# Selecting a core's own rows on TensorE: sixteen-column products beside the transpositions, and column tiles for the residual

## The chip, the cores and the metric

The kernel runs on the 8 cores of one Trainium2 chip. Each core has a tensor engine (TensorE, PE in the profile), a vector engine (VectorE, DVE), a scalar engine (ScalarE, ACT), GpSimd (POOL) and a queue engine for transfers (SyncE, SP). The cores don't talk to each other: each computes what it needs of the first layer for all 1024 tokens, and of the second layer the output rows of its own 128 tokens. Core c owns the tokens c, c + 8, c + 16 and so on. The metric is the device time in microseconds (us) of the slowest core.

## What is computed

```python
x  = L0_attn_x                              # (1, 1024, 256), fp32
xn = layernorm(x)
s  = attention_16_heads_of_16(xn)           # causal, rope, biases
g  = silu(quantised_swiglu(xn))             # hidden 704
x  = x + s * g
xn = layernorm(x)
q  = rope(xn @ Wq)                          # 16 heads of 128, own rows only
k, v = rope(xn @ Wk), xn @ Wv               # 4 heads of 128, all rows
s  = causal_attention(q, k, v) @ Wo
logits = xn @ Wr.T                          # router over 8 experts
w  = softmax(logits), only the two largest kept
g  = silu(sum_e w[e] * expert_e(xn) + shared(xn))
x  = x + s * g
```

Queries, router, experts and the last sum are needed for a core's own rows alone. The change is about how these rows are taken out of what all rows share: once the layer-normed rows in transposed form (`xoT`, 2 blocks of 128 features by 128 own tokens), and once the untransposed rows of `x` for the last sum.

## The kernel before

The program is a row of blocks, each with a hand-written order for every engine; semaphores tie them. `norm_project0` and `attention0` are layer 0's attention, `out0_project1` holds layer 0's feed-forward, the second layer norm, keys and values, the router and the gated feed-forward of layer 1, and `attention1` is layer 1's attention with the last sum. Tokens lie in 8 tiles t of 128 (NT = 8); a tile holds 16 own tokens of each core (`ROWS_T`).

In `out0_project1` TensorE's order around the change is a loop over the tiles: `key_value(t)` (12 products of 512 columns for keys and values), `norm_transposed(t + 2)` (two transpositions of the normed tile into the bank `N[t % 2]`, L832), and `to_tp("K", t - 2)` (four transpositions of rotated keys, L872). Then come `logits` (L880), `gate_up1(0)` to `gate_up1(4)` (L893) with the last two key transpositions between, the queries (L901) and the down product (L910). `key_value(t)` writes two banks that alternate with t, so it waits for VectorE's rotation of tile t - 2. `gate_up1(2)` waits for the first experts' hidden values, which need the router's weights.

ScalarE copies the transposed tile out of the bank, rounded (`norm_hi`, L990); VectorE subtracts this from the bank (`norm_lo`, L1166), and the two parts `xn_hi` and `xn_lo` feed the key products. VectorE also rotates the keys (`rope_k`, three terms, L1179 to L1185), and GpSimd adds the terms.

The transposed own rows are made by VectorE in `pick`. A column of a token belongs to core n if its number is n modulo 8. For each n in turn the strided columns are multiplied by a mask (`small["pick"]`, 1 for this core and 0 for the others) and added up, for `xn_hi` and `xn_lo` apart: 16 steps for tokens of tiles 0 to 3 (spread behind the rotations of tiles 2 and 3), 16 for tiles 4 to 7, and one sum of both parts (L1271), which sets `xo_done`. The rotations of tiles 6 and 7 and then the router's steps (from L1286) stand behind it in VectorE's queue.

In `attention1` TensorE's order is a list of steps: scores of unit u (L1385, then the mask L1387), one product of `own_rows` in steps 1 to 8 (L1392), transpositions of the probabilities (L1404), products with the values (L1417) and output products (L1430). `own_rows(t)` multiplies `sel[:, t, :]` (128 tokens by 128 own rows, ones where a token is an own row) with tile t of `x`, all eight into one accumulation in `Y`. ScalarE copies `Y` out in a later step.

`sel` and the weights of layer 1 are loaded in `load_layer1` and `load_queries1`; `w1["waits"]` is the wait for all of them.

Of the kernel before, what the change touches and what calls it, by code (L numbers as in the profile page):

```python
# [677 lines left out]
def out0_project1(nc, att, w0, w1, s_down, sc, x0, s_tok, xn_hi, xn_lo, x_tok, xn_tok, ident, small, kT, v, qT, gate):  # L678
# [24 lines left out]
    with Scope(nc) as s:  # L703
# [10 lines left out]
        xo = [s.sb(f"b1_xo_{n}", [P, NK, P], F32) for n in ("hi", "lo")]  # L714
# [35 lines left out]
        pick_done, xo_done = [s.sem(f"b1_pick_{n}") for n in ("hi", "lo")], s.sem("b1_xo_done")  # L750
# [15 lines left out]
        with nc.Block() as block:  # L766
# [9 lines left out]
            def _(pe):  # L776
# [49 lines left out]
                def norm_transposed(t):  # L826
                    pe.wait_ge(norm_done, t + 1)
                    if t >= 2:

                        pe.wait_ge(lo_done, t - 1)  # L830
                    for k in range(NK):
                        last = pe.transpose(N[t % 2][:, k * P:k * P + P], xn_tok[:, t, k * P:k * P + P], ident[:, :])  # L832
                    last.then_inc(xT_ready, 1)
# [42 lines left out]
                def logits():  # L876

                    pe.wait_ge(xo_done, 1)
# [53 lines left out]
                for sem, value in w1["waits"]:  # L932

                    pe.wait_ge(sem, value)
# [24 lines left out]
            def _(act):  # L959
# [32 lines left out]

                def values(t):
# [39 lines left out]
                for t in range(NT):  # L1033
                    values(t)
                    if t + 2 < NT:
                        norm_hi(t + 2)
                    if t == 1:
                        deviation(1)
# [52 lines left out]
            def _(dve):  # L1091
# [102 lines left out]
                def pick(c, steps):  # L1194

                    own = slice(c * P // NC, (c + 1) * P // NC)
                    for n in steps:
                        for part, src in enumerate((xn_hi, xn_lo)):
                            cols = f32(src[:, :, :]).rearrange("p k (r c) -> p k r c", c=CORES)[:, :, own, n]
                            if n == 0:  # L1200

                                dve.wait_ge(lo_done, TH * (c + 1))
                                step = dve.tensor_scalar(xo[part][:, :, own], cols, small["pick"][:, 0:1], None, ALU.mult)
                            else:

                                dve.wait_ge(pick_done[part], CORES * c + n)
                                step = dve.scalar_tensor_tensor(xo[part][:, :, own], cols, small["pick"][:, n:n + 1],
                                                                xo[part][:, :, own], ALU.mult, ALU.add)
                            step.then_inc(pick_done[part], 1)
# [525 lines left out]
```

## Time and profile before

| | before |
|---|---|
| median of 3 runs | 421.35 us (419.8 to 431.1) |
| the profiled execution's own time | 420.19 us |
| its span, slowest core (core 5) | 418.6 us; the cores from 414.3 to 418.6 |
| TensorE busy | 356.2 us, 85% of the span |
| VectorE busy | 257.6 us, 62% |
| ScalarE busy | 190.9 us, 46% |
| GpSimd busy | 73.3 us, 18% |

All rows are of core 5. The span counts from its first to its last instruction; the execution's own time has 1.6 us more. Busy shares are averages over stages that are bound by different engines, so they say little about one stage. In the timelines a row is a run of equal instructions: its start, the time to the end of the last one, the engine, the line of the kernel, the operation, what it writes and reads, the shape and the count; what stands in brackets is the idle time ahead of it and who ended it. [...] In the names `second` is the layer-normed tile, `m_bank` any of the eight banks of `out0_project1`, `b_xoT` the transposed own rows, `a_Y` the bank of the residual rows.

### The profile page before, as it was taken

How to read it: one execution, taken by the hardware profiler on the slowest of the kernel's cores; microseconds unless marked ns; L12 is line 12 of the kernel's file. 1: busy time of each engine (PE TensorE's matmuls, PEld its weight loads, DVE VectorE, ACT ScalarE, POOL GpSimd, SP SyncE). 2: the span in 40 equal slices, each digit the busy share in tenths (PEclk: the TensorE clock that was granted, in tenths of full speed). 3: DMA queues.
4: the chain of work that ended last, by engine and by line, in shares of the span. 5: the costliest groups of instructions: out<-in, count | busy, mean ns of one | idle time of the engine just before them, and what ended most of it. 6: DMA issues, size and time to landing. Idle time of an engine off the chain costs nothing. (4 is left out here: it accounts for less than half of the span.)

```text
span 418.6 us, 7974 instructions; the slowest of 8 cores (414.3 to 418.6 us)
## 1 busy us (share of the span) xinstructions
PE 356.2 (85%) x2446; PEld 252.4 (60%) x2446; DVE 257.6 (62%) x509; ACT 190.9 (46%) x371; POOL 73.3 (18%) x108
## 2 busy tenths in 40 slices
PE   0286898799999999997867899998696899799996
PEld 0166797576366365462437778877475557466665
DVE  2769754993877878771016773658799532576540
ACT  0334764023766766768834343454232422444430
POOL 2258680000000000000000530203212213000000
PEclk9997999655999999999998999999799999999999
DMA  6700000000000000000009997000000000600000
GB/s 155 180 16 0 3 2 0 4 0 3 4 2 3 4 2 4 2 3 3 1 2 271 329 342 244 1 2 1 1 2 1 2 0 0 204 0 2 0 2 13
DMA packets 6296, 18.88 MB, mean 45 GB/s; under 512 B 1264, under 2 KB 3568, under 8 KB 5488
## 3 DMA queue, kind: packets, MB, share of 16 engines
q1 hardware_dynamic: 6256, 18.37, 14.5%
q8 instruction: 22, 0.36, 0.3%
q14 instruction: 18, 0.15, 0.1%
HBM read 18.11 MB, written 0.13 MB: 44 GB/s over the span
## 5 line engine op out<-in xcount | busy, mean ns | idle before, releaser
L654 DVE TENSOR_REDUCE a_part<-v_raw 128x4 f32<-128x512 f32 (+1 forms) x94 | 56.3, 631 | 10.4 <-PE v_raw L521 6.7
L609 ACT ACTIVATE a_prob<-v_raw 128x512 f32<-128x512 f32 (+1 forms) x89 | 46.1, 547 | 31.2 <-PE v_raw L543 22.9
L654 DVE TENSOR_REDUCE a_part<-a_ring 128x4 f32<-128x512 f32 (+1 forms) x66 | 39.7, 626 | 15.1 <-PE a_ring L521 14.3
L609 ACT ACTIVATE a_prob<-a_ring 128x512 f32<-128x512 f32 (+1 forms) x71 | 38.5, 568 | 22.9 <-PE a_ring L543 18.5
L513 PE MATMUL v_raw<-kz,qz 64*128 64x512 f32 (+3 forms) x113 | 43.9, 459 | 1.1 <-ACT vz L598 1.0
L563 PE MATMUL a_O<-a_prob,vz 128*32 128x512 f32 (+3 forms) x384 | 41.0, 515 | 3.8 <-ACT a_prob L609 3.7
L535 PE MATMUL v_raw<-qz,kz 64*128 64x512 f32 (+3 forms) x103 | 39.0, 435 | 1.4 <-DVE a_part L654 1.3
L535 PE MATMUL a_ring<-qz,kz 64*128 64x512 f32 (+3 forms) x89 | 32.5, 428 | 0.2 <-DVE a_part L654 0.2
L513 PE MATMUL a_ring<-kz,qz 64*128 64x512 f32 (+3 forms) x79 | 31.6, 460 | 0.4 <-PEq L159 0.3
L513 PEld LDWEIGHTS v_raw<-kz,qz 64*128 64x128 f32 x113 | 21.9, 211 | 16.6 <-issue 15.8
L1483 DVE TENSOR_REDUCE a_neg_max<-a_S 128x1 f32<-128x256 f32 (+3 forms) x16 | 13.2, 823 | 20.2 <-PE a_S L1387 20.2
L535 PEld LDWEIGHTS v_raw<-qz,kz 64*128 64x128 f32 x103 | 18.8, 196 | 8.0 <-issue 7.2
L1080 POOL TENSOR_TENSOR b_rot<-b_t 128x512 f32<-128x512 f32 x12 | 15.6, 1303 | 45.1 <-DVE b_t L1185 45.1
L1458 ACT ACTIVATE a_prob<-a_S,a_neg_max 128x256 f32<-128x256 f32 (+3 forms) x16 | 12.7, 794 | 22.8 <-DVE a_neg_max L1483 21.1
L637 POOL CAST a_neg_parts<-a_neg 128x8 fp32r<-128x8 f32 x16 | 2.6, 189 | 116.0 <-DVE a_neg L664 116.0
L1385 PE MATMUL a_S<-kT,qT 128*128 128x512 f32 (+1 forms) x48 | 20.0, 526 | 2.9 <-ACT a_prob L1458 1.9
L513 PEld LDWEIGHTS a_ring<-kz,qz 64*128 64x128 f32 x79 | 16.3, 213 | 9.9 <-issue 9.2
L1417 PE MATMUL a_O<-a_pT,first 128*128 128x512 f32 (+3 forms) x64 | 20.0, 436 | 0.7 <-DVE a_pT L1498 0.7
L176 PE MATMUL p_tp<-ident,second 128*128 128x128 f32 x16 | 4.3, 424 | 18.4 <-DVE second L259 18.4
L535 PEld LDWEIGHTS a_ring<-qz,kz 64*128 64x128 f32 x89 | 15.9, 194 | 5.9 <-issue 5.8
L81 PE MATMUL m_bank<-xn_hi,f_w_hi 128*128 128x512 f32 x48 | 18.8, 392 | 0.0
L81 PE MATMUL m_bank<-xn_lo,f_w_hi 128*128 128x512 f32 x48 | 18.8, 392 | 0.0
(232 smaller groups left out, 954.0 us busy)
## 6 DMA issues: line engine op xcount, KB each, us to landing
wf<-in_wf SPq DMA_DIRECT2D x6, 384.0 KB, 6.4
wq<-in_wq SPq DMA_DIRECT2D x1, 2048.0 KB, 29.7
a_wo<-in_wo SPq DMA_DIRECT2D x1, 2048.0 KB, 9.8
wd<-in_wd SPq DMA_DIRECT2D x1, 1792.0 KB, 25.4
wg<-in_wg SPq DMA_DIRECT2D x1, 1760.0 KB, 16.5
wu<-in_wu SPq DMA_DIRECT2D x1, 1760.0 KB, 21.3
first<-in_x_tok SPq DMA_DIRECT2D x4, 256.0 KB, 5.8
x_tok<-in_wkv SPq DMA_DIRECT2D x1, 1024.0 KB, 12.4
```

What stands on the lines that cost most here:

```text
L81: last = pe.matmul(out, a, b, start=start and n == 0, stop=stop and n == 3 * len(terms) - 1, skip_group_check=not check)
L176: last = pe.transpose(tp[b][:, at:at + P], xn_tok[:, t, k * P:k * P + P], ident[:, :])
L513: last = pe.matmul(bank[:, at:at + w], qz[rows, i // QBLOCKS, pair, i % QBLOCKS * P:i % QBLOCKS * P + P], kz[rows, pair, k:k + w], start=T ...
L535: last = pe.matmul(bank[:, at:at + w], kz[rows, pair, j * P:j * P + P], qz[rows, q // HALF, pair, q % HALF:q % HALF + w], start=True, stop ...
L563: last = pe.matmul(O[32 * hh:32 * hh + 32, q - c * HALF:q - c * HALF + w], vz[:, j, HG * g + hh, :], prob[:, quad % RING, hh, at:at + w], ...
L609: act.activation(prob[:, n // HG % RING, hh, 0:w], bank_of(("E", n))[:, 0:w], ACT.Exp).then_inc(exp_done, 1)
L654: dve.tensor_reduce(part[:, c, g % 2, by_side(hh), slot:slot + w // P], bank_of(("S", step))[:, 0:w].rearrange("p (b x) -> p b x", x=P), AX.X,
L1080: pool.tensor_tensor(rot[:, r % 2, :], t1[:, r % 2, :], t2[:, r % 2, :], ALU.add).then_inc(rot_done, 1)
L1385: pe.matmul(S[u % 2][:, at:to], qT[:, g, a, :, :].rearrange("p h i -> p (h i)"), kT[:, g, at:to], start=True, stop=to != n)
L1417: last = pe.matmul(O[:, a * P:QB * P], v[:, j, g * DH1:g * DH1 + DH1], pT[g % 2][:, j, a:QB, :].rearrange("p a c -> p (a c)"), start=j == ...
L1458: act.activation(prob[:, u % RP, 0:n], S[u % 2][:, 0:n], ACT.Exp, bias=neg_max[:, u:u + 1], accum_out=sums[:, u:u + 1]).then_inc(exp_done, 1)
L1483: dve.tensor_reduce(neg_max[:, u:u + 1], S[u % 2][:, 0:length(u)], AX.X, ALU.max, negate=True)\
```

## The change

The transposed own rows come from TensorE. Beside each transposition of a normed tile, with the same 128x128 block as the loaded operand, there is a product with the tile's 16 columns of `sel`; it writes 16 columns of the free half of the bank `N[t % 2]`. The even tiles' columns gather in one bank, the odd tiles' in the other. ScalarE copies them into `xoT` in two pairs of small copies (`own_columns`), behind the transposed tile 7 and behind the values of tile 6, each when VectorE's subtraction of the last tile in that bank is done. VectorE's picks and their sum are gone. The wait for all weights moves, on TensorE, from ahead of `logits` to ahead of the first transposition.

The residual rows are made in two steps instead of eight. The own rows of two neighbouring tiles are 32 rows of the result, so a product with 32 columns of `sel` writes 32 partitions of `Y`: four such products, on four column tiles of TensorE, cover the even tiles in step 1, and four the odd tiles in step 2.

```diff
                 def norm_transposed(t):
                     pe.wait_ge(norm_done, t + 1)
+                    if t == 0:
+
+                        for sem, value in w1["waits"]:
+                            pe.wait_ge(sem, value)
                     if t >= 2:
 
                         pe.wait_ge(lo_done, t - 1)
+                    own = slice(t * ROWS_T, t * ROWS_T + ROWS_T)
                     for k in range(NK):
-                        last = pe.transpose(N[t % 2][:, k * P:k * P + P], xn_tok[:, t, k * P:k * P + P], ident[:, :])
+                        pe.transpose(N[t % 2][:, k * P:k * P + P], xn_tok[:, t, k * P:k * P + P], ident[:, :])
+                        last = pe.matmul(N[t % 2][:, D + k * ROWS + own.start:D + k * ROWS + own.stop],
+                                         xn_tok[:, t, k * P:k * P + P], w1["sel"][:, t, own], start=True, stop=True)
                     last.then_inc(xT_ready, 1)
...
                 def logits():
 
-                    pe.wait_ge(xo_done, 1)
+                    pe.wait_ge(xo_done, 2)
...
-                for sem, value in w1["waits"]:
-
-                    pe.wait_ge(sem, value)
                 logits()
...
+                def own_columns(odd):
+
+                    act.wait_ge(lo_done, NT - 1 + odd)
+                    tiles = lambda x: x.rearrange("p k (a b i) -> p k a b i", b=2, i=ROWS_T)[:, :, :, odd, :]
+                    for k in range(NK):
+                        last = act.activation(tiles(xoT[:, :, :])[:, k, :, :], tiles(N[odd][:, D:2 * D].rearrange("p (k r) -> p k r", k=NK))[:, k, :, :],
+                                              ACT.Copy)
+                    last.then_inc(xo_done, 1)
...
                         norm_hi(t + 2)
+                    if t + 3 in (NT, NT + 1):
+                        own_columns(t + 3 - NT)
...
                     rope_k(t - 2)
-                    if t < NT - 2:
-                        pick(0, range((t - TH) * CORES // 2, (t - TH + 1) * CORES // 2))
-                pick(1, range(CORES))
-                for done in pick_done:
-                    dve.wait_ge(done, NC * CORES)
-                dve.tensor_tensor(xoT[:, :, :], xo[0][:, :, :], xo[1][:, :, :], ALU.add).then_inc(xo_done, 1)
                 for t in (NT - 2, NT - 1):
                     rope_k(t)
...
-                def own_rows(t):
-
-                    pe.matmul(Y[:, 0:D], sel[:, t, :], x_tok[:, t, :], start=t == 0, stop=t == NT - 1)\
-                        .then_inc(own_ready, 1)
+                def own_rows(second):
+
+                    for n in range(NT // 2):
+                        t, rows = 2 * n + second, slice(2 * ROWS_T * n, 2 * ROWS_T * (n + 1))
+                        pe.matmul(Y[rows, 0:D], sel[:, t, rows], x_tok[:, t, :], start=second == 0, stop=second == 1)\
+                            .then_inc(own_ready, 1)
...
-                    if 1 <= step < NT + 1:
+                    if step in (1, 2):
                         own_rows(step - 1)
```

The order of three places follows, before and after (an x at a row's end is a count).

On VectorE, behind the rotation of the keys of tile 5, the program had this at the end of the picks and up to the router's first step (`b_t` are the terms of the rotation, `m_sm` the router's maximum):

```order
L1207 SCALAR_TENSOR_TENSOR b_xo_lo<-xn_lo,pick,b_xo_lo 128x2x64
L1271 TENSOR_TENSOR b_xoT<-b_xo_hi,b_xo_lo 128x256
L1179 TENSOR_TENSOR b_t<-m_bank,rope_k 128x512
L1183 TENSOR_TENSOR b_t<-m_bank,rope_k 128x4x64
L1185 TENSOR_TENSOR b_t<-m_bank,rope_k 128x4x64
L1179 TENSOR_TENSOR b_t<-m_bank,rope_k 128x512
L1183 TENSOR_TENSOR b_t<-m_bank,rope_k 128x4x64
L1185 TENSOR_TENSOR b_t<-m_bank,rope_k 128x4x64
L1286 TENSOR_REDUCE m_sm<-m_bank 128x1
```

and has this now, from the subtraction of tile 7 on:

```order
L1181 TENSOR_TENSOR xn_lo<-m_bank,xn_hi 128x2x128
L1194 TENSOR_TENSOR b_t<-m_bank,rope_k 128x512
L1198 TENSOR_TENSOR b_t<-m_bank,rope_k 128x4x64
L1200 TENSOR_TENSOR b_t<-m_bank,rope_k 128x4x64
L1194 TENSOR_TENSOR b_t<-m_bank,rope_k 128x512
L1198 TENSOR_TENSOR b_t<-m_bank,rope_k 128x4x64
L1200 TENSOR_TENSOR b_t<-m_bank,rope_k 128x4x64
L1194 TENSOR_TENSOR b_t<-m_bank,rope_k 128x512
L1198 TENSOR_TENSOR b_t<-m_bank,rope_k 128x4x64
L1200 TENSOR_TENSOR b_t<-m_bank,rope_k 128x4x64
L1278 TENSOR_REDUCE m_sm<-m_bank 128x1
```

The three rotations of tiles 5, 6 and 7 follow each other, with no pick between them and no sum.

On TensorE, at the transposition of tile 5, between the key and value products of two tiles, the program had this (`b_rot` are the rotated keys):

```order
L81 MATMUL m_bank<-wkv_hi,xn_lo 128x512
L832 MATMUL m_bank<-ident,second 128x128 x2
L872 MATMUL m_bank<-ident,b_rot 128x128 x4
L81 MATMUL m_bank<-wkv_hi,xn_hi 128x512
L81 MATMUL m_bank<-wkv_lo,xn_hi 128x512
```

and has this now:

```order
L81 MATMUL m_bank<-wkv_hi,xn_lo 128x512
L837 MATMUL m_bank<-ident,second 128x128
L838 MATMUL m_bank<-sel,second 128x16
L837 MATMUL m_bank<-ident,second 128x128
L838 MATMUL m_bank<-sel,second 128x16
L879 MATMUL m_bank<-ident,b_rot 128x128 x4
L81 MATMUL m_bank<-wkv_hi,xn_hi 128x512
```

Two products of 16 columns stand between and behind the two transpositions of each tile.

On TensorE, in the first steps of `attention1`, the program had this:

```order
L1385 MATMUL a_S<-kT,qT 128x512
L1387 MATMUL a_S<-mask,ident_bf 128x256
L1392 MATMUL a_Y<-x_tok,sel 128x256
L1385 MATMUL a_S<-kT,qT 128x512
L1385 MATMUL a_S<-kT,qT 128x256
L1387 MATMUL a_S<-mask,ident_bf 128x256
L1392 MATMUL a_Y<-x_tok,sel 128x256
L1385 MATMUL a_S<-kT,qT 128x512 x2
L1387 MATMUL a_S<-mask,ident_bf 128x256
L1392 MATMUL a_Y<-x_tok,sel 128x256
```

and has this now:

```order
L1377 MATMUL a_S<-kT,qT 128x512
L1379 MATMUL a_S<-mask,ident_bf 128x256
L1386 MATMUL a_Y<-x_tok,sel 32x256 x4
L1377 MATMUL a_S<-kT,qT 128x512
L1377 MATMUL a_S<-kT,qT 128x256
L1379 MATMUL a_S<-mask,ident_bf 128x256
L1386 MATMUL a_Y<-x_tok,sel 32x256 x4
L1377 MATMUL a_S<-kT,qT 128x512 x2
L1379 MATMUL a_S<-mask,ident_bf 128x256
```

Steps 1 and 2 hold four products on column tiles each, and the steps from the third on hold none.

## Rows read from the trace of the kernel before

**Rows 1.** Stretches: width, busy us (count) of PE, PEld, DVE, ACT, POOL, clock, DMA.

```profile
296.00:306.00 10.00, 6.54 (x22) 5.46 (x23) 9.23 (x23) 1.22 (x4) 2.69 (x2) 0.66 0.00 1
306.00:314.50 8.50, 7.29 (x41) 5.97 (x39) 7.60 (x18) 4.02 (x9) 1.50 (x2) 1.00 0.01 2
331.00:356.00 25.00, 23.54 (x98) 15.90 (x98) 8.32 (x21) 6.23 (x12) 5.09 (x4) 1.00 0.00 1
```

**Rows 2.** VectorE's groups, 300 to 323 us: count, busy us, mean ns, idle before.

```profile
L1207 DVE SCALAR_TENSOR_TENSOR b_xo_hi<-xn_hi,pick,b_xo_hi 128x128 f32<-128x128 f32 x14 | 8.3, 594 | 0.0
L1207 DVE SCALAR_TENSOR_TENSOR b_xo_lo<-xn_lo,pick,b_xo_lo 128x128 f32<-128x128 f32 x14 | 7.4, 527 | 0.0
```

**Rows 3.** VectorE's timeline: start, us, line, operation, out<-in, shape, idle before.

```profile
312.41 0.41 DVE L1166 TENSOR_TENSOR xn_lo<-m_bank,xn_hi 128x256 fp32r<-128x256 f32 x1
...
313.67 0.41 DVE L1185 TENSOR_TENSOR b_t<-m_bank,rope_k 128x256 f32<-128x256 f32 x1
...
322.42 0.42 DVE L1271 TENSOR_TENSOR b_xoT<-b_xo_hi,b_xo_lo 128x256 f32<-128x256 f32 x1
...
325.29 0.15 DVE L1286 TENSOR_REDUCE m_sm<-m_bank 128x1 f32<-128x8 f32 x1
```

**Rows 4.** Timeline of TensorE's products, same columns.

```profile
299.46 0.66 PE L832 MATMUL m_bank<-ident,second 128*128 128x128 f32 x2 [3.99 <-DVE second L1161]
...
305.67 0.38 PE L832 MATMUL m_bank<-ident,second 128*128 128x128 f32 x2
...
312.70 0.60 PE L872 MATMUL m_bank<-ident,b_rot 128*128 128x128 f32 x4
314.53 0.47 PE L81 MATMUL m_bank<-wkv_hi,xn_hi 128*128 128x512 f32 x1 [1.24 <-DVE xn_lo L1166]
...
317.38 0.60 PE L872 MATMUL m_bank<-ident,b_rot 128*128 128x128 f32 x4
317.74 0.47 PE L81 MATMUL m_bank<-wkv_hi,xn_hi 128*128 128x512 f32 x1
...
320.60 0.60 PE L872 MATMUL m_bank<-ident,b_rot 128*128 128x128 f32 x4
322.99 0.58 PE L880 MATMUL m_bank<-wr,b_xoT 128*128 128x8 f32 x4 [1.79 <-DVE b_xoT L1271]
324.36 1.42 PE L893 MATMUL m_bank<-wg,b_xoT 128*128 128x352 f32 x4 [0.79 <-DVE b_t L1185]
...
331.50 1.42 PE L893 MATMUL m_bank<-wg,b_xoT 128*128 128x352 f32 x4 [1.29 <-DVE b_hh L1309]
```

**Rows 5.** Timeline of TensorE's weight loads.

```profile
299.70 0.87 PEld L872 LDWEIGHTS m_bank<-ident,b_rot 128*128 128x128 f32 x4
...
305.78 0.47 PEld L872 LDWEIGHTS m_bank<-ident,b_rot 128*128 128x128 f32 x4
...
322.96 0.52 PEld L880 LDWEIGHTS m_bank<-wr,b_xoT 128*128 128x128 f32 x4 [2.00 <-issue]
```

**Rows 6.** Chain of waits, last stage: start, us, what.

```profile
361.07 0.43 PE a_Y L1392 x2
...
369.81 0.43 PE a_Y L1392 x2
...
375.85 0.43 PE a_Y L1392 x2
```

**Rows 7.** Timeline: column tiles of the first attention; bank copy in the last.

```profile
126.48 0.64 PE L563 MATMUL a_O<-a_prob,vz 128*32 128x256 f32 x8
127.05 0.50 PE L513 MATMUL v_raw<-kz,qz 64*128 64x512 f32 x1
...
369.11 0.59 ACT L1466 ACTIVATE a_pT<-a_X 128x512 f32<-128x512 f32 x1
...
370.08 1.04 PE L1404 MATMUL a_X<-ident,a_prob 128*128 128x128 f32 x8
```

**Rows 8.** The page: transfer rate of the core in 40 equal slices.

```profile
GB/s 155 180 16 0 3 2 0 4 0 3 4 2 3 4 2 4 2 3 3 1 2 271 329 342 244 1 2 1 1 2 1 2 0 0 204 0 2 0 2 13
```

More of the change, by code:

```diff
@@ L713, in out0_project1 @@
         hT = s.sb("b1_hT", [P, FB1, P], F32)
-        xo = [s.sb(f"b1_xo_{n}", [P, NK, P], F32) for n in ("hi", "lo")]
+        s.sb("b1_room", [P, 2 * NK * P], F32)
         xoT, cmp = s.sb("b1_xoT", [P, NK, P], F32), s.sb("b1_cmp", [P, 3, E1 * E1], F32)
@@ L749, in out0_project1 @@
         xT_ready, hi_done, lo_done = s.sem("ln_xT_ready"), s.sem("ln_hi_done"), s.sem("ln_lo_done")
-        pick_done, xo_done = [s.sem(f"b1_pick_{n}") for n in ("hi", "lo")], s.sem("b1_xo_done")
+        xo_done = s.sem("b1_xo_done")
         logits_ready, route, exp_done = s.sem("b1_logits_ready"), s.sem("b1_route"), s.sem("b1_exp_done")
@@ L1192, in rope_k @@
                         rope(t, A[t % 2], w1["rope_k"][:, t, :], n)
[L1194 to L1209, printed above, removed]
                 for n in range(NC * NK):
```

## The prediction

> **What bounds the kernel now.** I read the chain of waits first. It shows only the last stage, the attention of layer 1, and there it is TensorE almost alone: the products that fetch the residual rows (L1392) lie on it five times, 0.43 us each, from 361.07 to 375.85 [rows 6]. Everything ahead of that stage has to be read from the timelines, engine by engine. The stage that the change touches runs from about 296 to 331 us: layer norm, keys and values, then the router and its gate.
>
> There the table of stretches says that VectorE is busy for 7.60 of 8.5 us while ScalarE has 4.02 [rows 1]. VectorE's groups say with what: 28 steps of L1207, 8.3 and 7.4 us [rows 2]. These are the picks, the masked sums that collect this core's 128 transposed rows. The timeline of VectorE shows what stands behind them [rows 3]: the subtraction of token tile 6 (L1166) comes only at 312.41, the last term of the rotation of tile 4 behind it (L1185) only at 313.67, and the sum that closes the picks (L1271) only at 322.42. The router's first step on VectorE (L1286) follows two more rotations and starts at 325.29.
>
> TensorE's timeline shows who waits [rows 4]. It idles 3.99 us before the transposition of tile 4 (299.46), for the layer norm; this is not the change's matter. The granted clock of 296 to 306 is 0.66 [rows 1], a stretch partly at the lower level, 1.2 GHz. Then TensorE waits 1.24 us ahead of 314.53 (keys of tile 6, which write the bank that the late rotation of tile 4 reads), 1.79 us ahead of 322.99 (logits, which need the picks) and 1.29 us ahead of 331.50 (third gate product, which needs the router's result). From 331 to 356 it is busy for 23.54 of 25 us [rows 1], so what is won at 331.50 arrives at the last stage.
>
> **The change part by part.** *Picks off VectorE.* All 32 steps and the sum go. VectorE then has only subtractions and rotations, each of which comes as soon as ScalarE's copy or the keys are there.
>
> *Sixteen-column products on TensorE.* Each token tile gets two, behind its two transpositions. An fp32 product is two records, as the four records of the logits for two products show, so each tile adds four weight loads and four short streams. The nearest row is the logits: four loads of the same size with 8 columns take 0.52 us [rows 5]; less the last one's 0.19 (0.52 holds three pitches and one load), a pitch of 0.11 us. Four transpositions have the same pitch: 0.47 us with 0.14 for one [rows 5]. So a tile costs 4 x 0.11 = 0.44 us more. Bounds: nothing, if the loads all slip under other work (a gain is excluded, the four records take no wait away); and 4 x (0.19 + 0.25) = 1.76 us, if no load overlaps its stream, with 0.25 for one record's stream (0.58 less three pitches of 0.11) [rows 4, 5]. I take 0.44, since load-bound rows of both kinds show it.
>
> The Trainium skill (TensorEngine Tiling (Array Packing), section Instruction Overhead) prices a small matmul otherwise: about 60 cycles each, whatever the columns. At 2.4 GHz that is, as an estimate, 25 ns, 0.10 us a tile, and the sum below would come to 414.6. The row of the logits speaks against it, since 8 columns paced at 0.11.
>
> Tiles 0 and 1 are transposed while TensorE waits for the last feed-forward step, and tiles 2 and 3 add 0.88 in front of the idle 3.99 us: hidden. Were that cover gone, the four would cost 4 x 0.44 = 1.76. Tile 4 runs at the lower clock, where the four loads take 0.87 [rows 5]: a pitch of 0.21, 0.85 us for four, which is 0.43 of work at the full clock once this returns. Tiles 5 to 7 add 0.44 each. Sum: 1.75 us of TensorE ahead of the keys of tile 6.
>
> *Where TensorE then stands.* The transposition of rotated tile 3 starts at 312.70 and takes 0.36 (317.38 to 317.74) [rows 4], so without any wait the keys of tile 6 could start at 313.06. With 1.75 more: 314.81, 0.28 later than today. The rotation of tile 4 is done by then, with no pick ahead of it. The logits could start when tile 5's rotated transposition is out, 320.60 + 0.36 = 320.96 today, 321.24 after; they start at 322.99 now. **At the logits 1.75 us are won.**
>
> *The router.* VectorE starts it at 325.29 now, since two rotations (2.87 us from 322.42, with the closing sum) stand between. After the change these are done: tile 7's needs the first half of its keys, 317.74 + 0.28 + 1.43 = 319.5 (half of the 2.86 from 317.74 to 320.60), and takes (2.87 - 0.43) / 2 = 1.2, so 320.7. The logits end at 321.24 + 0.58; with some 0.13 for the signal (the logits follow the closing sum by as much), the router starts at 321.95. **3.34 us are won there**, and with unchanged steps the third gate product starts at 328.16. TensorE is ready for it earlier: 321.24 + 0.44, then the 5.85 us that lie between 324.36 and 330.21 (331.50 less 1.29), gives 327.53. So the router still ends last, and 3.34 holds.
>
> *Copies on ScalarE.* Two copies of 128x64 for the even tiles, two for the odd. A copy of 128x512 takes 0.59 [rows 7], so one of 64 takes between nothing and that, a pair at most 1.2 us. They are in front of the key copy of tiles 3 and 4 and wait for VectorE's subtractions, done by then. ScalarE has 4.5 of 8.5 us free in this stretch. The second pair starts when the values of tile 6 are copied, 314.81 + 2.86 + 0.59 = 318.3, and the logits come at 321.24: nothing. Without this cover it would be up to 1.2.
>
> *Moved wait.* TensorE now waits for all weights before tile 0 is transposed. The page's transfer rates are high in slices 22 to 25 of 40, so up to 262 us, and 1 or 2 GB/s in the next eight [rows 8]. Tile 0 is transposed behind the last feed-forward step but one, some 20 us later: nothing.
>
> *Residual rows in four column tiles.* Eight products of 0.43 become two groups of four. The trace has such groups: eight records of 128x256 in the first attention begin at 126.48 and the next work begins at 127.05, 0.57 us later; their own end is after 0.64 [rows 7]. I take 0.64 for a group with its changes of tiling. The first group lies in a wait for ScalarE and costs nothing. The second is on the chain, 0.64 - 0.43 = 0.21 dearer than today. The other six products vanish; four of them lie on the chain. But the one at 369.81 [rows 6] and the one before it free nothing: the transpositions at 370.08 need the bank that ScalarE's copy (369.11, 0.59 us) empties at 369.70 [rows 7], and with the 0.21 and some 0.14 for the signal that is 370.05 again. The last two free 0.86. **0.86 us** (ends: -0.21 if the later waits eat all, 4 x 0.43 - 0.21 = 1.51 if none does).
>
> **Sum.** 3.34 + 0.86 = 4.20 us. The profiled execution took 420.19 us (span 418.6 and 1.6 around it): 420.2 - 4.2 = **416.0 us**. The median of the runs shown is 421.35, so 416.0 is 1.3% below it.
>
> **Rivals.** *Loads hidden:* if streams are what counts and loads slip under them, the 1.75 us fall away and the router starts earlier by them: 414.2. The logits' 0.11 pitch speaks against it; 0.05. The rule that the Trainium skill states (above) lies near this case.
>
> *The lower clock stays away:* the idle of 3.99 us shrinks by up to the 0.88 of tiles 2 and 3. From 299.46 to 305.67 would at the full clock take 2 x 0.11 + 0.36 + 2.86 = 3.44 instead of 6.21, 2.8 us better: 413.2. For it: the idle is shorter. Against: it would have to happen on every slow core; 0.12.
>
> *Dear products, the other side:* alternating transposition and product drains the array, each load waits. At 1.76 a tile the shift grows by 4 x 1.32 = 5.3 us, and the time is 421.3, slower than before. It decides from 0.44 + 4.2/4 = 1.49 a tile. Against: the transpositions at 317.38 pass into the key products at 317.74 without a gap [rows 4]. For: no row alternates them one by one. 0.12, mostly at half that price, 418.
>
> *The picks were hidden after all:* TensorE is nearly full here, and on a core where it stays at the lower clock it, not VectorE, ends last; then only the last stage gains: 419.3. Chance 0.12.
>
> *The lower clock lasts on:* it fell behind 3.99 us without products and is back by 306. If it came back only at the logits, the work from 305.67 to 321.24 would take twice its 15.6 us: 431.6. The gain is gone once it lasts 8.4 us longer. The dense key products, 2.86 us of each tile, speak against it; 0.03.
>
> **Chances and range.** The forecast (415 to 417) gets 0.56; the rivals 0.05, 0.12, 0.12, 0.12 and 0.03. The range 413.2 to 419.5 leaves out the upper half of the dear products, the long lower clock and the lower half of the one that stays away, 0.15 in all, and a little of the hidden picks. Some 2% is what a measurement of this kernel can tell from no change: faster by more (under 412.9) needs the second rival and luck besides, 0.07; slower by more is the last rival, 0.03; 0.90 lies between.
>
> **What would show it.** Right: no wait of TensorE ahead of the keys of tile 6 and next to none ahead of the logits; loads of the sixteen-column products 0.11 apart; the router's first step 3 us earlier, right behind the logits; third gate product still waiting for the router; column groups of about 0.6 us, transpositions of the fourth unit still waiting for ScalarE. Wrong: a pitch over 0.2 a load, a lower clock after 306, or waits of TensorE for ScalarE's copies.

## The result, and the profile after

The changed kernel takes 417.04 us (median of 21 runs, 415.63 at the least), the kernel before 421.35 in the runs beside it: the ratio is 0.9921, 95% interval 0.9898 to 0.9945, which is 0.8% faster and within 2% of no change. The ratio leaves out executions in which one die ran at a lower clock, such as one of the changed kernel at 448.09 us, so it isn't that of the medians. The profiled execution takes 415.75 us with a span of 414.2 (before 420.19 and 418.6): 4.44 us less, where 4.20 was forecast.

The stretches come first: width, busy us (count) of PE, PEld, DVE, ACT, POOL, granted clock, DMA share, GB/s. They are those of [rows 1], the last one shifted with the work.

```profile
296.00:306.00 10.00, 7.00 (x26) 5.93 (x27) 5.18 (x14) 1.02 (x3) 2.54 (x2) 0.66 0.01 2
306.00:314.50 8.50, 8.50 (x54) 7.37 (x55) 3.37 (x9) 4.00 (x11) 2.56 (x2) 1.00 0.00 0
327.50:352.50 25.00, 23.65 (x99) 16.04 (x100) 8.18 (x20) 6.31 (x13) 5.08 (x4) 1.00 0.01 1
```

VectorE's 7.60 of 8.5 us have become 3.37, and TensorE's 7.29 have become all 8.5. The engine that bounds this stage has changed. The stretch at a granted clock of 0.66, partly at 1.2 GHz, is there as before.

TensorE's timeline (start, us, line, operation, out<-in, tile, shape, count, idle before), to be laid beside [rows 4]. A transposition is one record, and a sixteen-column product (L838) is two, so x2 there is one product:

```profile
299.00 0.45 PE L837 MATMUL m_bank<-ident,second 128*128 128x128 f32 x1 [3.81 <-DVE second L1176]
...
305.71 0.27 PE L837 MATMUL m_bank<-ident,second 128*128 128x128 f32 x1
305.81 0.29 PE L838 MATMUL m_bank<-sel,second 128*128 128x16 f32 x2
305.96 0.31 PE L837 MATMUL m_bank<-ident,second 128*128 128x128 f32 x1
306.10 0.29 PE L838 MATMUL m_bank<-sel,second 128*128 128x16 f32 x2
306.24 0.64 PE L879 MATMUL m_bank<-ident,b_rot 128*128 128x128 f32 x4
...
309.47 0.27 PE L837 MATMUL m_bank<-ident,second 128*128 128x128 f32 x1
...
320.65 0.51 PE L887 MATMUL m_bank<-wr,b_xoT 128*128 128x8 f32 x4
321.01 1.43 PE L900 MATMUL m_bank<-wg,b_xoT 128*128 128x352 f32 x4
...
326.27 0.60 PE L879 MATMUL m_bank<-ident,b_rot 128*128 128x128 f32 x4
327.85 1.42 PE L900 MATMUL m_bank<-wg,b_xoT 128*128 128x352 f32 x4 [0.98 <-DVE b_hh L1301]
```

The waits of 1.24 and 1.79 us are gone, and the logits run straight into the first gate product (the 0.79 is gone too). One wait is left up to the third gate product, and it is still for the router. A tile now takes 305.71 to 309.47 = 3.76 us.

VectorE and ScalarE in the same stage, timelines with the same columns, VectorE for [rows 3]:

```profile
320.10 0.42 DVE L1200 TENSOR_TENSOR b_t<-m_bank,rope_k 128x256 f32<-128x256 f32 x1
321.26 0.17 DVE L1278 TENSOR_REDUCE m_sm<-m_bank 128x1 f32<-128x8 f32 x1 [0.75 <-PE m_bank L887]
...
326.23 0.17 DVE L1294 TENSOR_TENSOR m_wt<-m_e,m_rank 128x8 f32<-128x8 f32 x1
326.99 1.33 DVE L1301 SCALAR_TENSOR_TENSOR b_hh<-m_bank,m_wt,b_sg 128x176 f32<-128x176 f32 x4 [0.59 <-PE m_bank L900]
```

```profile
314.29 0.34 ACT L1002 ACTIVATE b_xoT<-m_bank 128x64 f32<-128x64 f32 x2
...
317.75 0.34 ACT L1002 ACTIVATE b_xoT<-m_bank 128x64 f32<-128x64 f32 x2
```

The last rotation is over at 320.52, the router waits for the logits alone, and ScalarE's copies are done 2.5 us before the logits.

The last stage, TensorE's timeline (the places of [rows 6, 7]), the first scores of the kernel before ahead of it:

```profile
356.04 0.67 PE L1385 MATMUL a_S<-kT,qT 128*128 128x256 f32 x2 [1.00 <-PEq L766]
```

```profile
352.39 0.67 PE L1377 MATMUL a_S<-kT,qT 128*128 128x256 f32 x2 [1.00 <-PEq L766]
...
357.15 0.27 PE L1379 MATMUL a_S<-mask,ident_bf 128*128 128x256 bf16 x1
357.35 0.64 PE L1386 MATMUL a_Y<-x_tok,sel 128*32 128x256 f32 x8
357.92 1.98 PE L1377 MATMUL a_S<-kT,qT 128*128 128x512 f32 x4
...
362.79 1.10 PE L1377 MATMUL a_S<-kT,qT 128*128 128x512 f32 x2 [1.58 <-ACT a_prob L1452]
...
366.53 1.06 PE L1398 MATMUL a_X<-ident,a_prob 128*128 128x128 f32 x8 [0.20 <-ACT a_pT L1460]
```

A group of column tiles (L1386) is 0.57 us from its start to the next scores. The transpositions of the fourth unit wait for ScalarE's copy, as the prediction said.

### The profile page after: what moved, and what is told of

Its sections match the earlier page's. It is cut to its first block and busy times, and to the rows that moved or that the text cites. A ratio compares the mean times of both kernels' runs of the same rounds, so it can differ in the third digit from the quotient of the medians.

```text
span 414.2 us, 7977 instructions; the slowest of 8 cores (411.8 to 414.2 us)
## 1 busy us (share of the span) xinstructions
PE 357.1 (86%) x2478; PEld 254.3 (61%) x2478; DVE 243.8 (59%) x476; ACT 191.7 (46%) x375; POOL 72.7 (18%) x108
## 5 line engine op out<-in xcount | busy, mean ns | idle before, releaser
L563 PE MATMUL a_O<-a_prob,vz 128*32 128x512 f32 (+3 forms) x384 | 40.1, 505 | 3.8 <-ACT a_prob L609 3.7
```

The costliest lines, as they stand in the source:

```text
L563: last = pe.matmul(O[32 * hh:32 * hh + 32, q - c * HALF:q - c * HALF + w], vz[:, j, HG * g + hh, :], prob[:, quad % RING, hh, at:at + w], ...
```

## The experiments

The time is that of the slowest of eight cores, and tile 5 is transposed anywhere between 299 and 308 us on a core. The stretch from tile 4 to tile 5 alone, part of it at the lower clock, takes 5.04 to 6.25 us on the cores of the kernel before. So the whole time tells half a per cent badly. The table gives stretches of the trace, each the median over the eight cores of the profiled execution: from the first transposition of tile 5 to the logits; from the router's first step to the first gated hidden piece; from the transposition of tile 5 to the first scores; and from there to the end. On a kernel's cores they agree within some 0.5 us, but for one core of the kernel with added products at 52.31. The ratio is that of the whole times to the kernel before on the same chip.

| Kernel | tile 5 to logits | router to hidden piece | tile 5 to scores | scores to end | ratio (95%) |
|---|---|---|---|---|---|
| before | 17.28 | 5.36 | 50.36 | 62.55 | |
| changed | 14.96 | 5.73 | 46.70 | 61.92 | 0.9921 (0.9898 to 0.9945) |
| columns alone | 14.96 | 5.73 | 46.70 | 62.66 | 0.9883 (0.9814 to 0.9952) |
| rows alone | 17.29 | 5.37 | 50.48 | 61.80 | 0.9976 (0.9934 to 1.0018) |
| six tiles without products | 13.88 | 5.73 | 45.62 | 61.89 | 0.9850 (0.9785 to 0.9916) |
| products added, picks kept | 17.74 | 5.36 | 50.94 | 62.54 | 1.0031 (0.9991 to 1.0070) |
| products twice | 16.29 | 5.73 | 48.03 | 61.81 | 0.9966 (0.9929 to 1.0004) |
| both groups in step 1 | 14.96 | 5.73 | 46.70 | 61.14 | 0.9838 (0.9797 to 0.9879) |
| products behind both transpositions | 15.09 | 5.73 | 46.83 | 61.93 | 0.9867 (0.9821 to 0.9914) |
| logits early | 13.10 | 6.38 | 45.49 | 61.88 | 0.9861 (0.9824 to 0.9898) |
| both edits | 13.13 | 6.38 | 45.52 | 61.12 | 0.9856 (0.9810 to 0.9901) |
| changed, once more | 14.96 | 5.73 | 46.70 | 61.92 | 0.9896 (0.9856 to 0.9936) |
| forty waits on VectorE | 14.96 | 5.38 | 46.34 | 61.85 | 0.9870 (0.9821 to 0.9919) |

**Each part alone.** The changed kernel with the residual products of before (`own_rows` is that of before too):

```diff
...
-                    if step in (1, 2):
+                    if 1 <= step < NT + 1:
                         own_rows(step - 1)
```

> The changed kernel with the eight residual products of before, one a step, in place of the two column-tile groups. Theory (each part is worth what the prediction's own stages say): the router still starts 3.3 to 3.6 us earlier, and from the first scores to the end of the span it takes the 62.6 us of before, so about 3.5 us less than before in the same run (ratio near 0.992) and some 0.8 us more than the changed kernel. Rival A (the columns carry the whole 4.4 us of the two profiles): as the changed kernel, no 0.8 us apart. Rival B (picks were hidden after all): within 0.8 us of before.

And the reverse, the kernel before with only the column tiles (with the `own_rows` of the changed kernel):

```diff
...
-                    if 1 <= step < NT + 1:
+                    if step in (1, 2):
                         own_rows(step - 1)
```

> The kernel before with only the residual rows changed to two groups of four column tiles. Theory: the first scores start where they started before, and the stretch from there to the end of the span shortens from 62.6 to 61.8 us, since the two single products ahead of the later scores go and the second group costs 0.1 to 0.2 us more; so 0.7 to 0.9 us less than before (ratio near 0.998). Rival A (all eight products cost what they last): 8 x 0.43 - 2 x 0.57 = 2.3 us less. Rival B (nothing but the wait for ScalarE's copy ends there): no change.

The two add up, each in its own stage: the columns take 3.66 us out of the stretch up to the scores and nothing after it (62.66 against 62.55), the rows 0.75 us after it and nothing ahead (50.48 against 50.36). Together that is 4.41, where the changed kernel gains 4.29 over both stretches. The whole times don't tell this apart (the ratio of the columns alone even came out below that of both together); the stretches do. "All eight products cost what they last" falls: 0.75 is not 2.3. Part of the rest went into the wait ahead of the sixth scores, columns alone first, rows alone second:

```profile
362.13 1.10 PE L1377 MATMUL a_S<-kT,qT 128*128 128x512 f32 x2 [0.71 <-ACT a_prob L1450]
```

```profile
365.88 1.10 PE L1385 MATMUL a_S<-kT,qT 128*128 128x512 f32 x2 [1.58 <-ACT a_prob L1460]
```

The two products that no longer stand there, 2 x 0.43, are waited for again: 0.71 became 1.58. The next two are waited for again ahead of the fourth unit's transpositions: with the rows alone these start 14.14 us behind the first scores (369.62 less 355.48), before 14.04 (370.08 less 356.04). The gain comes from the last two products, behind that point.

**What a sixteen-column product costs.** First without those of tiles 2 to 7:

```diff
-                        pe.transpose(N[t % 2][:, k * P:k * P + P], xn_tok[:, t, k * P:k * P + P], ident[:, :])
-                        last = pe.matmul(N[t % 2][:, D + k * ROWS + own.start:D + k * ROWS + own.stop],
-                                         xn_tok[:, t, k * P:k * P + P], w1["sel"][:, t, own], start=True, stop=True)
+                        last = pe.transpose(N[t % 2][:, k * P:k * P + P], xn_tok[:, t, k * P:k * P + P], ident[:, :])
+                        if t < 2:
+                            last = pe.matmul(N[t % 2][:, D + k * ROWS:D + k * ROWS + ROWS],
+                                             xn_tok[:, t, k * P:k * P + P], w1["sel"][:, t, :], start=True, stop=True)
```

> The changed kernel without the sixteen-column products of tiles 2 to 7: tiles 0 and 1, ahead of which TensorE waits anyway, take one product per half over all 128 own columns each, so that the copies have something to read; the own rows of the other tiles are left out of the transposed rows. VectorE has no picks either. Theory: the pitch from tile to tile falls from 3.76 to the 3.40 us of before, the logits come 4 x 0.36 = 1.4 us earlier than in the changed kernel, the gate products still wait for the router, and all of it reaches the end: 5.8 us less than before (ratio near 0.986). Rival (the products lie in TensorE's shadow, as loads hidden): no more than 0.3 us less than the changed kernel.

Up to the logits 14.96 becomes 13.88, 0.36 a tile for tiles 5, 6 and 7, and all of it is still there at the scores (46.70 to 45.62). "Loads hidden" would have moved nothing. Then each product twice:

```diff
-                        last = pe.matmul(N[t % 2][:, D + k * ROWS + own.start:D + k * ROWS + own.stop],
-                                         xn_tok[:, t, k * P:k * P + P], w1["sel"][:, t, own], start=True, stop=True)
+                        for again in range(2):
+                            last = pe.matmul(N[t % 2][:, D + k * ROWS + own.start:D + k * ROWS + own.stop],
+                                             xn_tok[:, t, k * P:k * P + P], w1["sel"][:, t, own], start=True, stop=True)
```

> The changed kernel with each sixteen-column product issued twice into the same columns. Theory (a product costs what it showed in the changed kernel, 0.36 us for the two of a tile, and TensorE has no wait left in this stretch to hide it): the pitch from tile to tile goes from 3.76 to 4.1 us, from the transposition of tile 5 to the first scores 46.7 becomes 47.8 us, and the time is 1.4 us above the changed kernel, ratio to before near 0.994. Rival A (the price lies in the change between transposition and product, not in the product): under 0.15 us a tile more, ratio 0.990 or 0.991. Rival B (loads pile up, as the dear products had it): over 0.8 us a tile more, as slow as before.

Neither the theory nor a rival: 48.03 less 46.70 is 1.33, 0.44 a tile, not 0.36. The second product of a pair costs more than the first. TensorE's timeline of that kernel shows it: with two products in a row the next transposition follows 0.36 us behind the first product (312.59 to 312.95), with one it was 0.15 (305.81 to 305.96).

```profile
312.48 0.27 PE L837 MATMUL m_bank<-ident,second 128*128 128x128 f32 x1
312.59 0.51 PE L839 MATMUL m_bank<-sel,second 128*128 128x16 f32 x4
312.95 0.31 PE L837 MATMUL m_bank<-ident,second 128*128 128x128 f32 x1
313.09 0.52 PE L839 MATMUL m_bank<-sel,second 128*128 128x16 f32 x4
```

So both transpositions first, then both products:

```diff
                         pe.transpose(N[t % 2][:, k * P:k * P + P], xn_tok[:, t, k * P:k * P + P], ident[:, :])
+                    for k in range(NK):
                         last = pe.matmul(N[t % 2][:, D + k * ROWS + own.start:D + k * ROWS + own.stop],
                                          xn_tok[:, t, k * P:k * P + P], w1["sel"][:, t, own], start=True, stop=True)
```

> The changed kernel with the two transpositions of a tile first and its two sixteen-column products behind them, in place of one by one in turn. Theory (a product costs its own 0.14 us wherever it stands): pitch 3.73 to 3.79 us, time as the changed kernel within 0.2 us. Rival (each change between a transposition and a product costs): three changes become one, the pitch falls to 3.6 us or below, 0.6 us less than the changed kernel.

```profile
304.51 0.38 PE L837 MATMUL m_bank<-ident,second 128*128 128x128 f32 x2
304.73 0.52 PE L839 MATMUL m_bank<-sel,second 128*128 128x16 f32 x4
305.09 0.63 PE L880 MATMUL m_bank<-ident,b_rot 128*128 128x128 f32 x4
```

The pitch is 3.82, the two transpositions take 0.22 and the four records 0.36; up to the scores it is 0.13 us slower than one by one. So both missed, and the rival, that each change of kind costs, has it the wrong way round: a transposition between two products makes the second cheaper. The timeline of TensorE's weight loads in the changed kernel shows where, beside the products of the same time above:

```profile
305.71 0.30 PEld L838 LDWEIGHTS m_bank<-sel,second 128*128 128x128 f32 x2
305.85 0.22 PEld L837 LDWEIGHTS m_bank<-ident,second 128*128 128x128 f32 x1
305.96 0.34 PEld L838 LDWEIGHTS m_bank<-sel,second 128*128 128x128 f32 x2
```

The first load of a product starts with the stream of the transposition ahead of it (305.71). Its second load starts 0.11 later (0.30 less the 0.19 of one load), and the load for the next transposition only 0.03 behind that one (305.85). Record by record the products show the same (starts at 305.81, 305.85 and the next transposition at 305.96): the first record behind a transposition passes on after 0.03 us, every other one after 0.11. That makes 0.03 + 0.11 = 0.14 for one product and 0.03 + 3 x 0.11 = 0.36 for two in a row, as measured. The rest of the 0.36 a tile lies in the transpositions behind a product, which take 0.14 in place of 0.11 (305.96 to 306.10) and, for the four of the keys, 0.39 in place of 0.36. This fits a load that slips under the transposition's stream and not under sixteen columns, but no run here takes the load apart from the stream.

**Products added, picks kept.** The kernel before with the products of the changed kernel (the wait for all weights moves ahead of the first transposition, as there):

```diff
...
+                        last = pe.matmul(N[t % 2][:, D + k * ROWS + own.start:D + k * ROWS + own.stop],
+                                         xn_tok[:, t, k * P:k * P + P], w1["sel"][:, t, own], start=True, stop=True)
```

> The kernel before with the sixteen-column products added beside the transpositions, their results unused; VectorE's picks stay and still feed the router. Theory (in the kernel before TensorE waits for VectorE there, 1.24 us ahead of the key transposition of tile 4 and 1.79 us ahead of the logits): the products of tiles 4 to 6 eat 1.1 us of the first wait and the last 0.36 us of the second, VectorE's picks are as late as before, and the time moves by less than 0.5 us. Rival (the picks follow TensorE tile by tile, so every product delays them too): 1.4 us slower than before.

Both missed. From tile 5 to the logits it is 0.46 us more, and from tile 4 to tile 5, on cores with the shortest such stretch, 5.33 and 5.41 in place of 5.04 and 5.05: together some 0.8 of the 1.44 that four tiles add. At the scores it is 0.58; the last 0.12 goes with TensorE's clock behind the logits (below, under the clock). VectorE of that kernel (its core 1) shows why part of the products passes on, and TensorE below it:

```profile
299.36 0.42 DVE L1169 TENSOR_TENSOR xn_lo<-m_bank,xn_hi 128x256 fp32r<-128x256 f32 x1 [1.09 <-ACT xn_hi L993]
...
305.65 0.42 DVE L1169 TENSOR_TENSOR xn_lo<-m_bank,xn_hi 128x256 fp32r<-128x256 f32 x1 [1.01 <-ACT xn_hi L993]
```

```profile
322.11 0.58 PE L886 MATMUL m_bank<-wr,b_xoT 128*128 128x8 f32 x4 [2.31 <-DVE b_xoT L1274]
```

Up to tile 5 VectorE waits for the high part, which ScalarE copies behind the transposition; what is late on TensorE is late there as well. The products of tiles 4 and 5 therefore pass on, and those of tiles 6 and 7 mostly go into waits. VectorE was the bound only from about tile 5 on.

**What is still on the path.** The logits ahead of the values of tile 7, the router's first steps ahead of the last rotation:

```diff
                     for to, at, ready in ((A[t % 2], 0, k_ready), (B[t % 2], KVW, v_ready)):
+                        if t == NT - 1 and at:
+                            logits()
...
                 chain(dve.tensor_scalar(e[:, 0, :], lt, sm[:, 0:1], None, ALU.subtract))
+                rope_k(NT - 1)
```

> The changed kernel with the logits moved ahead of the values of tile 7 (both ScalarE copies of the own columns follow the high parts of tile 7), the router's first two steps ahead of the rotation of tile 7 on VectorE, the exponential ahead of the values of tile 7 on ScalarE. Theory (TensorE still waits 0.98 us for the router ahead of the third gate product): the router starts 1.8 us earlier, the third gate product follows the transposition of tile 7's keys without a wait, and from the transposition of tile 5 to the first scores 46.7 becomes 45.7 us; ratio to before near 0.990. Rival A (the copies, the exponential's table and the values of tile 7 queue on ScalarE): TensorE waits for ScalarE or for the rotation of tile 7 ahead of the second gate product, and half or more of the 0.98 stays. Rival B: the next wait behind takes it up, no change at the first scores.

```profile
327.44 0.60 PE L881 MATMUL m_bank<-ident,b_rot 128*128 128x128 f32 x4
327.88 1.40 PE L902 MATMUL m_bank<-wg,b_xoT 128*128 128x352 f32 x4
```

No wait is left ahead of the third gate product, and 1.21 us are gone at the scores, more than the 0.98 that the trace gave as idle: that is counted from the transpositions' modelled end, while the next product can start 0.44 us behind their start. In the changed kernel that makes 327.85 - (326.27 + 0.44) = 1.14. The 6.38 from the router to the hidden piece holds the rotation of tile 7, which now lies between.

Both groups of column tiles in step 1:

```diff
-                    if step in (1, 2):
-                        own_rows(step - 1)
+                    if step == 1:
+                        own_rows(0)
+                        own_rows(1)
```

> The changed kernel with both groups of column tiles in step 1, where TensorE waits 1.08 us for ScalarE's exponential ahead of the third scores. Theory (only the second group stands on the chain, 0.57 us from its start to the next scores): the stretch from first scores to the end falls from 61.9 to 61.3 us, wait of 1.08 down to 0.5, ratio to before near 0.991. Rival (what is won is waited for again ahead of the sixth scores, where TensorE already waits 1.58 us for ScalarE): that wait grows by 0.57 and the stretch stays at 61.9.

```profile
356.53 0.27 PE L1379 MATMUL a_S<-mask,ident_bf 128*128 128x256 bf16 x1
356.73 1.07 PE L1386 MATMUL a_Y<-x_tok,sel 128*32 128x256 f32 x16
358.45 1.53 PE L1377 MATMUL a_S<-kT,qT 128*128 128x512 f32 x4 [0.65 <-ACT a_prob L1453]
359.81 0.27 PE L1379 MATMUL a_S<-mask,ident_bf 128*128 128x256 bf16 x1
359.92 1.88 PE L1377 MATMUL a_S<-kT,qT 128*128 128x512 f32 x4
```

The stretch falls by 0.78. The group on the chain cost 0.57 and 0.09 ahead of it: behind the mask the group starts after 0.20 us (357.15 to 357.35), scores after 0.11 (359.81 to 359.92). I put the 0.09 down to the change of tiling, which no run here tries by itself. The rest of the 0.78 lies in the waits behind.

Both edits together (the two diffs above), and the changed kernel beside them:

> The changed kernel with both edits that gained: logits and router ahead of the values of tile 7, and both column-tile groups in step 1. Theory (the two lie in different stages, one after the other on the path to the end, so they add): 45.5 us from the transposition of tile 5 to the first scores and 61.1 from there to the end, 2.0 us less than the changed kernel run beside it (ratio between them near 0.995). Rival (the later stage's gain needs the timing of the earlier one): less than 1.3 us together.

> The changed kernel once more, so that the last version stands beside it on the same chip. Every reason given so far: 46.7 us from the transposition of tile 5 to the first scores, 61.9 from there to the end, 4 us less than before.

They add in the stretches: 45.52 and 61.12, 1.98 us less than the changed kernel. The ratios of the whole times, 0.9856 and 0.9896, lie 1.7 us apart, but their intervals overlap, so the 2 us are shown by the stretches, not by the whole times.

**A pause on VectorE.** Between the router's last step and the first hidden piece VectorE idles 0.59 us in the changed kernel (326.40 to 326.99 above). In the kernel before it was 0.24:

```profile
330.64 1.33 DVE L1309 SCALAR_TENSOR_TENSOR b_hh<-m_bank,m_wt,b_sg 128x176 f32<-128x176 f32 x4 [0.24 <-DVE m_wt L1302]
```

It is 0.24 on every core of the three kernels with picks and 0.59 on every core of those without, but for the one below. What the hidden piece needs of TensorE and ScalarE is done well ahead, at 323.63 and 325.13. Without the picks and their sum VectorE's program is shorter ahead of this place. Forty waits that are long satisfied, put where VectorE idles, move its later instructions along in its program again:

```diff
                 for t in range(TH, NT):
+                    for again in range(20 if t >= NT - 2 else 0):
+                        dve.wait_ge(lo_done, 1)
                     norm_lo(t)
```

> The changed kernel with forty waits on VectorE that are satisfied long before, twenty ahead of the subtraction of tile 6 and twenty ahead of that of tile 7, where VectorE idles some 2.07 us (twenty take about 1.4). It asks about the 0.42 us on VectorE between the last step of the router and the first gated hidden piece, which was 0.07 in the kernel before. Theory (it belongs to a place in VectorE's instruction stream): the pause goes elsewhere, the router's first step to the first hidden piece takes 5.36 us again in place of 5.73, and the third gate product comes 0.36 us earlier. Rival (it belongs to what ScalarE or TensorE do at that time): 5.73 as before.

```profile
324.29 0.17 DVE L1296 TENSOR_TENSOR m_wt<-m_e,m_rank 128x8 f32<-128x8 f32 x1
324.69 1.33 DVE L1303 SCALAR_TENSOR_TENSOR b_hh<-m_bank,m_wt,b_sg 128x176 f32<-128x176 f32 x4 [0.24 <-PE m_bank L900]
```

The pause is gone on all eight cores (5.38), and the 0.35 us arrive at the scores (46.34). Up to the logits nothing moved (14.96), so the pause belongs to the place of an instruction in VectorE's program, not to ScalarE or TensorE.

## Why the prediction was right, and which terms were off

**The bound.** Right: with the picks gone TensorE has no wait between 299.00 and 327.85, and the columns alone bring 3.66 us. "The picks were hidden after all" is out. Too simple was that VectorE bounds the whole stage: up to tile 5 it follows TensorE.

**Products, 0.44 a tile.** Measured 0.36, within the bounds of nothing and 1.76. What was off is the row it was priced by: four loads in a row at 0.11 [rows 5] are right for products behind products (0.44 for the repeated ones), but behind a transposition the pair of records takes 0.14, and with what it adds to the next transposition 0.18. "Dear products" is out. The rule of the Trainium skill (TensorEngine Tiling (Array Packing), section Instruction Overhead), about 60 cycles for a matmul of one column as of sixty, gave as an estimate 0.10 us a tile; the trace does not agree, 0.36 here, and 0.44 behind products. Only the first record behind a transposition, 0.03, comes near to it.

**Logits and router.** Measured against tile 4's transposition, in the two profiled executions, the router's first step came 25.83 us behind it before (325.29 less 299.46) and 22.26 after (321.26 less 299.00): 3.57 won, forecast 3.34. The 0.23 more are 0.20, most of it from the cheaper products of tiles 5 to 7 (17.32 to 14.94 up to the logits, where 2.18 less was forecast) and 0.10 from a router 0.61 behind the logits in place of 0.71, less 0.07 from tile 4 to 5 (6.71 against 6.21, forecast 0.43 more). At the third gate product it is 3.19 (32.04 and 28.85): the pause on VectorE takes 0.37 back. It was not in the sum, and it cancelled the cheaper products and more.

**Router still ends last.** Right. The margin set was 0.63 us (328.16 less 327.53); the trace counts 0.98, of which 0.35 is the pause, so without it the margin is as forecast. What early logits won there was 1.21.

**Copies and moved wait at nothing.** Right: no wait of TensorE for either.

**Residual rows, 0.86.** Between the two profiled cores 62.55 to 61.81 = 0.74; 0.63 in the median of the cores, 0.75 for the rows alone. From the fourth unit's transpositions to the end it is 0.85, as worked out (370.08 to 418.6 and 366.53 to 414.2). Off was what lies ahead of them: 14.14 from the first scores in place of 14.04, where neither gain nor loss was set. The second group itself was sized well, 0.66 with the 0.09 ahead of it against 0.64; the 0.10 lost there, with the wait for ScalarE's copy, was not taken apart.

**The sum.** 3.19 + 0.74 = 3.93 us; the other 0.46 of the 4.4 between the spans is tile 4's start, 299.46 and 299.00, which was no step of the change: over the eight cores that start lies between 296.0 and 300.2 us before and 296.6 and 299.0 after. So 416.0 against 415.75 was hit with one term too dear, one pause not seen, and some luck in the core. By the ratio the gain is 3.3 us (2.3 to 4.3), and the forecast of 4.2 lies near the upper end.

**The clock.** Neither rival came: on the slowest core the granted clock of 296 to 306 is 0.66 in both, and the idle before tile 4 is 3.81 for 3.99. What the prediction did not see is a second fall in the kernel before, on three of its eight cores, behind the waits on either side of the logits. On core 7 the granted clock of 320.0 to 323.3 is 0.50, the level of 1.2 GHz, and the first gate product takes 2.68 us in place of 1.42 (TensorE's timeline of that core):

```profile
319.94 2.68 PE L893 MATMUL m_bank<-wg,b_xoT 128*128 128x352 f32 x4 [0.78 <-DVE b_t L1185]
```

The other five cores have the same waits and keep the clock. Most of the loss was hidden, since the gate waits for the router anyway: from the router's first step to the scores it is 30.89 to 30.91 us on these three cores and 30.75 to 30.76 on the others. In the kernel with products added all eight fall there, and the core at 52.31 for longest, at a granted clock of 0.51 from 325 to 332. In the changed kernel, where these waits are gone, no core falls (1.00 from 308 to 328).

## What to carry to other kernels

Work taken off an engine that others wait for is worth what the next bound leaves; so lay the other engine's timeline out without waits before counting. A small product is cheaper behind a transposition (0.18 us of a tile's pitch here) than behind another small product (0.22), so interleave them. Short extra products belong in a stretch where TensorE waits anyway: the same group cost 0.66 us one step later.

## What the runs showed of the hardware

- A sixteen-column fp32 product with a new 128x128 operand takes 0.14 us behind a 128x128 transposition, start to start, and adds 0.18 to the pitch of the tile; a second one right behind it adds 0.22.
- VectorE paused 0.35 us at one place of its program on every core (0.59 in place of 0.24), with every wait ahead of it satisfied; forty instructions more ahead of it, and it was gone. What the engine does there was not tried.
- Some of VectorE's steps on SBUF alone are long while GpSimd rotates. In the kernel before, the pick from 308.86 took 1.38 us in place of 0.45; in the one with the early logits a router step on eight columns took 0.88 in place of 0.23, and both end with GpSimd's rotation or just behind it (308.79 to 310.07 for the pick, whose own end is 310.24). Others aren't: the router's reciprocal at 323.07, inside the same rotation, took its usual 0.16. VectorE and then GpSimd of the kernel with the early logits:

```profile
323.34 0.88 DVE L1285 TENSOR_SCALAR m_e<-m_e,m_sm 128x8 f32<-128x8 f32 x1
```

```profile
322.92 1.27 POOL L1098 TENSOR_TENSOR b_rot<-b_t 128x512 f32<-128x512 f32 x1 [2.70 <-DVE b_t L1203]
```

The Trainium skill (SBUF — State Buffer, section SBUF: two separate sides) says that VectorE and GpSimd share a pair of ports, which VectorE's instruction needs in a two-port mode or with two SBUF inputs, and which the one that starts first keeps for its whole instruction. The rows agree for the pick, which has two such inputs, and for the end of the router step, 324.22 with the rotation's 324.19; which mode that step ran in the trace does not show, and no run here took the rotation away.
